# Where the output bias of the first attention is added: TensorE or POOL

### What does this kernel compute?

```python
x = x + tanh(g_xattn[0]) * L0_xattn(ctx, layernorm(x), ...)      # scan
x = x + tanh(g_ffn[0])   * L0_ffn(layernorm(x), ...)             # experts
x = x + tanh(g_xattn[1]) * L1_xattn(layernorm(x), ctx, ..., Wout, bout)
x = x + tanh(g_ffn[1])   * L1_ffn(layernorm(x), ...)             # second attention

def L1_xattn(x, ctx, pos, Wq, Wkv, Wout, bout):
    q = rope(x @ Wq)
    k, v = split(ctx @ Wkv)
    w = softmax(q @ rope(k).T * scale)      # 32 heads of 8
    return (w @ v) @ Wout + bout
```

### Which lines change?

The product of one row is taken out of `project`, and with it the row of ones. `bout` is loaded into all 128 partitions by a broadcast DMA, later than before and with a semaphore of its own. POOL multiplies it once by the tanh of the gate and adds it to the rows of x, four tiles before its first rotation of queries and four after its second, in each case after the layernorm ahead of the first attention has read them. VectorE's residual waits for these additions.

```diff
-        onesr = sb("onesr", [1, P])
-        bout = sb("bout", [1, C])
+        bout = sb("bout", [P, C])
...
-                    (identb[:, :], "identb"), (onesr[:, :], "onesr"), (bout[:, :], "bout"),
+                    (identb[:, :], "identb"),
...
                 if i == 20:
                     sp.wait_ge(S("hid_ready"), NF)
+                    sp.dma_start(bout[:, :], d["bout"].to_broadcast([P, C])).then_inc(S("ld_bout"), 16)
                     load(wq1[:, :, :], "wq1", "ld_late")
...
             def project(half, c, at):
...
                     for k in range(2):
-                        pe.matmul(dst, xnT[:, k, P * t:P * t + P], wout[:, k, :], start=(k == 0), stop=False)
-                    m = pe.matmul(dst, onesr[:, :], bout[:, :], start=False, stop=True)
+                        m = pe.matmul(dst, xnT[:, k, P * t:P * t + P], wout[:, k, :], start=(k == 0), stop=(k == 1))
                 m.then_inc(S("proj1"), 1)
...
+            def add_bias(half):
+
+                pool.wait_ge(S("xn2"), 4 * half + 4)
+                for t in range(4 * half, 4 * half + 4):
+                    m = pool.tensor_tensor(x[:, t, :], x[:, t, :], bout[:, :], ALU.add)
+                m.then_inc(S("bias_added"), 1)
+
+            pool.wait_ge(S("ld_bout"), 16)
+            link(pool.tensor_scalar(bout[:, :], bout[:, :], tg[:, 1:2], 0.0, ALU.mult, ALU.add))
+            add_bias(0)
             rotate(pool, link, 0, 1)
             for f in range(NF):
                 weigh(3 * NF + f)
...
             maxima_parts("1", 2, 3)
             rotate(pool, link, 1, 1)
+            add_bias(1)
             maxima_parts("1", 3, UNITS)
...
             def residual(n, turned, banks, gate, name, t0=0):
+                v.wait_ge(S("bias_added"), t0 // 4 + 1)
                 for c in range(n):
```

More of the change, by code:

```diff
@@ L590, in _ @@
                 ctx_job(j)
-            pe.wait_ge(S("ld_late"), 16 * 9)
+            pe.wait_ge(S("ld_late"), 16 * 7)
             pe.wait_ge(S("aux_read"), 18)
@@ L705, in _ @@
                         pe.wait_ge(S("n2_out"), 2)
-                        pe.wait_ge(S("ld_late"), 16 * 11)
+                        pe.wait_ge(S("ld_late"), 16 * 9)
                         q_half(0, 0, 0, 4)
```

### What did one profiled run look like?

How to read it: one execution, slowest core, us unless ns; L and a number is a source line. 1 busy time by engine, 2 the same in 40 slices (tenths; PEclk the granted TensorE clock), 3 DMA queues, 4 the chain that set the end, 5 groups by cost and what they waited for, 6 DMA issues and landing times. The chain is left out here.

```text
span 540.1 us, 7899 instructions
## 1 busy us (share of the span) xinstructions
PE 478.4 (89%) x2816; PEld 287.8 (53%) x2824; DVE 370.1 (69%) x667; ACT 270.8 (50%) x517; POOL 195.4 (36%) x224
## 2 busy tenths in 40 slices
PE   4369999899999999999999899989897796899995
PEld 1023367468667766867654555555544363445432
DVE  3797768996999898647877778773455579355212
ACT  3978966465555562422075666754444020344442
POOL 3345917999589547054335311101020030110100
PEclk9659979999999999999999999999899898699998
DMA  9818521554262157866761554300058007600001
GB/s 249 226 56 285 158 79 39 148 157 130 66 211 91 59 145 251 223 128 150 167 82 47 136 100 81 58 4 2 1 116 120 0 4 152 82 1 3 23 21 39
DMA packets 63570, 55.23 MB, mean 102 GB/s; under 512 B 6318, under 2 KB 52128, under 8 KB 63392
## 3 DMA queue, kind: packets, MB, share of 16 engines
q1 hardware_dynamic: 62668, 54.71, 40.9%
q10 hardware_dynamic: 864, 0.03, 0.1%
HBM read 45.35 MB, written 9.08 MB: 101 GB/s over the span
## 5 line engine op out<-in xcount | busy, mean ns | idle before, releaser
L1679 DVE TENSOR_REDUCE mx<-psum 128x2 f32<-128x512 f32 (+1 forms) x192 | 117.3, 643 | 56.0 <-PE psum L951 33.2
L1314 ACT ACTIVATE area<-psum 128x1024 f32<-128x1024 f32 x96 | 90.4, 952 | 73.0 <-PE psum L965 39.2
L1427 POOL TENSOR_TENSOR area<-area 128x1024 f32<-128x1024 f32 x31 | 74.0, 2391 | 45.8 <-DVE psum L1596 25.6
L626 PE MATMUL psum<-xnT,area 128*128 128x256 f32 x352 | 81.8, 380 | 1.1 <-DVE area L1729 1.1
L626 PEld LDWEIGHTS psum<-xnT,area 128*128 128x128 f32 x352 | 65.5, 190 | 17.1 <-issue 7.7
L1596 DVE TENSOR_TENSOR_SCAN psum<-psum,area 128x1024 f32<-128x1024 f32 x32 | 73.3, 2290 | 1.6 <-POOL area L1427 0.9
L536 PE MATMUL psum<-heads_w,ident 128*128 128x512 f32 x128 | 63.4, 618 | 6.1 <-DVE heads_w L1601 6.1
L1495 POOL TENSOR_SCALAR mr<-mx 128x32 f32<-128x32 f32 x12 | 2.9, 242 | 170.9 <-issue 102.7
L664 PE MATMUL psum<-area 72*128 72x256 bf16 x256 | 47.0, 273 | 6.7 <-issue 2.3
L1126 ACT ACTIVATE psum<-area,negA 128x255 f32<-128x255 f32 x128 | 52.9, 460 | 0.0
L644 PE MATMUL psum<-area 128*128 128x256 f32 x176 | 42.4, 380 | 0.5 <-DVE area L1731 0.5
(11 more groups left out here) (235 smaller groups left out, 720.0 us busy)
## 6 DMA issues: line engine op xcount, KB each, us to landing
area<-bcd SPq DMA_DIRECT2D x64, 256.0 KB, 3.5
kd<-parts SPq DMA_DIRECT2D x18, 256.0 KB, 3.9
area<-kd SPq DMA_DIRECT2D x8, 576.0 KB
area<-qd SPq DMA_DIRECT2D x24, 192.0 KB
area<-q2d SPq DMA_DIRECT2D x8, 384.0 KB
area<-twd SPq DMA_DIRECT2D x14, 128.0 KB, 3.4
qd<-parts SPq DMA_DIRECT2D x12, 128.0 KB, 4.3
q2d<-parts SPq DMA_DIRECT2D x12, 128.0 KB
```

The lines of the kernel that those rows point to most:

```text
L626: m = pe.matmul(psum[:, 6 + g % 2, L * n:L * n + L], gate_up_w[:, 4 * f + 2 * n + k, :], xnT[:, k, L * q:L * q + L], start=(k == 0), stop= ...
L1314: act.activation(Pb[2 * (g % 2) + kt][:, 0:2 * w2n].rearrange("p (a b) -> p a b", a=2), psum[:, 2 + 2 * kt:4 + 2 * kt, 0:w2n], ACT.Exp, sc ...
L1427: pool.tensor_tensor(dBu[i % 2], w[i // PAIRS].unsqueeze(1).to_broadcast([P, 2, 2, L]), Bs[i % BCR].unsqueeze(2).to_broadcast([P, 2, 2, L] ...
L1679: v.tensor_reduce(mx[:, s % 2, qt, h:h + 2], psum[:, at + jj, 0:2 * n].rearrange("p (j k) -> p j k", j=2), AX.X, ALU.max).then_inc(S("max" ...
```

### How long did it take before?

| | |
|---|---|
| time, median of 3 runs | 545.04 us (544.92 to 546.26) |
| profiled execution, its own time | 541.91 us |
| its span | 540.1 us |
| PE busy | 478.4 us (89%) |
| DVE busy | 370.1 us (69%) |
| ACT busy | 270.8 us (50%) |
| POOL busy | 195.4 us (36%) |
| PE on the chain that ended last | 22% of the span |

### What was expected?

TensorE's own order of work was taken to bound the kernel at the first attention's output projection. 545.04 - 4.96 (eight bias passes) + 0.2 (VectorE and wider load) = 540.3 us, between 538.3 and 542.6 us.

### Faster or slower?

The edit saved 1.2% of the run time.

The change takes 539.78 us (median of 4 runs, 537.34 to 540.42) beside 545.65 us before (median of 4, 544.92 to 546.95); the ratio is 0.9881, with a 95% interval of 0.9844 to 0.9919, so it is 4.4 to 8.5 us faster. The profiled execution took 539.74 us, its span is 537.9 us; PE is busy for 475.4 us of it instead of 478.4, POOL for 201.4 instead of 195.4. Executions of one kernel differ with the clock that TensorE is granted: medians are given over all of them, while ratios and their intervals leave out slow ones, those more than 1.5% above the kernel's fastest.

What follows compares the result with a forecast made beforehand.

Steps and rivals of the forecast that it cites:

- The product lies on the path, and its removal is time taken away: First attention's output projection, in the chain of waits: pieces follow without a gap, so removing eight bias passes shortens the kernel.
- Each pass is worth the 0.62 us that the chain puts down to it, 4.96 us in all: Output projection on TensorE: eight bias passes removed, four in each half, 8 x 0.62 = 4.96 us gained.
- POOL's additions of the bias to the rows fit into idle time: POOL, about 2.8 us each half: in 19.62 us idle before the rotation and 4.43 before the partial maxima, 1.6 to spare.
- The 0.2 us set aside for VectorE and the wider load: Loss of 0.2 us allowed for VectorE reading the same rows of x around the first addition and the wider bias load.
- The whole gain is carried to the end: Behind each projection: residual, norm, second attention's queries, their store and load start from its last product, so all 4.96 us reach the end.
- The clock as the way to a slower kernel: TensorE's 28 us behind the projection: granted clock falls from 0.88 to 0.65, 8.4 us more, ending at 548.7; slower has chance 0.04.
- main term: Eight bias passes of 0.62 us taken out of the output projection, 4.96 us in all.

### Why the time came out where it did

The main cause is that TensorE, on the chain that sets the end, no longer does eight bias products of one row. Each half of the projection fell from 6.72 and 6.53 us to 3.65 and 3.46 us, 6.14 us in all, and the kernel took 539.78 us instead of 545.65, a ratio of 0.9881 (0.9844 to 0.9919). With the products left out alone, and the bias with them, POOL and all loads as before, the kernel was 6.0 to 12.8 us faster; with POOL's additions and loads alone, and the products kept, it was between 3.9 us faster and 1.2 us slower.

- **The product lies on the path, and its removal is time taken away: right.** The projection's pieces followed one another in the chain, and its length fell by 3.07 us in each half, in every kernel without the product.
- **Each pass is worth the 0.62 us that the chain puts down to it, 4.96 us in all: mis-sized.** It is worth 0.77 us, 6.14 us in all. The chain ends a piece where the next begins, so part of what the product caused stood under its neighbours' name: their piece fell from 1.06 to 0.91 us. The path that loads the weights idled for 0.33 us at each change from 128 rows to one and back. With the bias product made 128 rows high, the gaps vanished and a tile took 1.29 us instead of 1.68; with a second one-row product set beside the first, only 0.44 us came on top. So of 0.77 us some 0.44 are the product itself and the rest goes with the two changes of height. Not every change of height costs this: loads of 75 rows followed those of 128 without a gap.
- The Trainium skill, "TensorEngine Tiling (Array Packing)", Key Properties, says that changing the tiling mode, not just the tile, drains TensorE. The trace agrees as far as the 0.33 us of idle time at each change between 128 rows and one go; that one row counts as another mode is our reading of it.
- **POOL's additions of the bias to the rows fit into idle time: right.** They took 2.78 and 2.80 us where about 2.8 were forecast, and left 1.67 us ahead of the row maxima where 1.6 were forecast. With them in the kernel and the products kept, the runs leave room for a cost of 1.2 us at most. The 0.2 us set aside for VectorE and the wider load are too small for the timed runs to show; VectorE's addition to x that ran beside POOL took 0.75 us as before.
- **The whole gain is carried to the end: within the intervals.** The timed gain of 4.4 to 8.5 us holds 6.14. The profiled spans alone differ by only 2.2 us. The profiled kernel of the change came to its first projection 3.08 us later (369.81 us instead of 366.73), with 0.93 granted between 260 and 330 us where before had 1.00, ahead of any code that lost its product. The kernel with the product kept and POOL added shows 0.95 there, and the two with the product done twice, which do what before does up to the projection, 0.95 and 0.93, so the product's absence does not make that dip. Between the projections it took 45.49 us instead of 43.55, with 0.75 granted from 405 to 418 us and 1.00 before; a second profiled execution of the same kernel had 1.00 there and took 43.42 us. From the second projection to the end of the span it took 116.5 us before and 115.5 and 116.1 us in these two, so nothing behind the projections takes the gain back.
- **The clock as the way to a slower kernel did not come.** In the 28 us behind the second projection 0.94 was granted instead of 0.88, and 0.62 instead of 0.65 in the next 10 us; the second profiled execution of the change had 0.88 and 0.65.

The forecast of 540.3 us (538.3 to 542.6) held the 539.78 us although its main term was 1.2 us short. The four runs of the change alone spread by 3.1 us and the timed gain is known to some 2 us either way, so the total could not have shown that; the closeness of 0.5 us is partly luck.

Open: both halves of the projection take the same in the change and in the kernel with the product left out alone, yet the medians differ by 3 us, within the intervals (the means of six executions of each by 0.9 us). And the kernel with the bias product 128 rows high was 4.6 us or more faster by its interval, where its pieces explain 2.7; its profiled execution had a higher clock, and no run tells cause from chance.

### What carries over to other kernels?

A one-row product between full ones costs more than its own piece in the chain: price it by the length of the whole stretch with and without it, or by the idle time of the weight loads on both sides. A bias can move to an engine with measured idle time ahead of its next user; where no engine has any, a bias product of full height, zeros in the other rows, is worth a try, since it took away the gaps here, though not the product's own time. Two profiles of a kernel whose clock varies can differ by more than the change; compare pieces at the same clock, and leave the total to the timed runs.

### What did the runs show of the hardware?

A weight load of one row took 182 ns beside 190 ns for 128 rows, both of 128 columns (the kernel before; shortest, median and longest in ns):

```profile
L803 PEld LDWEIGHTS psum<-bout,onesr x16: 181/182/184, 367.7 to 423.0; 1*128 1x128 f32 x16
L802 PEld LDWEIGHTS psum<-heads_w,xnT x32: 186/190/192, 366.7 to 422.3; 128*128 128x128 f32 x32
```

The Trainium skill, "TensorE: Matmul & The Clock Gate", LDWEIGHTS (loading the stationary operand), says that the columns set the load's time and not the rows; these rows agree, to 4%.

TensorE lost its clock here while it was busy. In the two kernels with 16 instead of eight one-row products the granted clock fell from 1.00 to 0.50, the lower of its two levels (1.2 of 2.4 GHz), in the middle of the first projection, while the records show TensorE busy for 8.00 of 8.00 us and 12.00 of 12.00 us. With the two products in a row the pieces of the projection went from 1.06 to 2.00 us. The two kernels were 11 and 13 us slower by their ratios, with intervals of 5.2 to 17.4 and 6.8 to 19.4 us, where the products at the full clock explain 3.5 and 6.6 us. With one product per tile both projections kept 1.00. That the additional products bring the fall rests on these runs alone: it came in three of the four projections of the two profiled executions, and in none of the profiled kernels with one product per tile or without it.
